# A transformer block on one core: VectorE's first sum placed earlier, two lower halves a set later, down blocks in another bank order, more lots masked by VectorE

**Profiler page.** How to read it: one execution, slowest core, us unless ns; L and a number is a source line. 1 busy time by engine, 2 the same in 40 slices (tenths; PEclk the granted TensorE clock), 3 DMA queues, 4 the chain that set the end, 5 groups by cost and what they waited for, 6 DMA issues and landing times.

```text
span 1597.0 us, 24894 instructions
## 1 busy us (share of the span) xinstructions
PE 1490.0 (93%) x9032; PEld 613.6 (38%) x9032; DVE 1120.8 (70%) x2151; ACT 872.7 (55%) x1444; POOL 798.2 (50%) x982
## 2 busy tenths in 40 slices
PE   4899999989999899899999899999999999999997
PEld 2333334333333333333333233444444444444443
DVE  5757855688766787756777657777677677767765
ACT  5345765666566567566667655552465155604441
POOL 4325754676675676666576535552355235421112
PEclk8999999999999999999999999999999999999999
DMA  5321242123332223321335642226121612161002
GB/s 185 93 54 33 62 93 54 28 76 100 85 95 77 84 66 94 98 55 26 100 98 160 188 98 83 82 87 171 50 89 47 159 50 100 37 145 40 14 1 79
DMA packets 149628, 133.26 MB, mean 83 GB/s; under 512 B 95617, under 2 KB 99713, under 8 KB 149249
## 3 DMA queue, kind: packets, MB, share of 16 engines
q1 hardware_dynamic: 149504, 131.67, 29.4%
HBM read 53.76 MB, written 31.46 MB: 53 GB/s over the span
## 4 chain that ended last, share of the span: by engine, by line
PE 71%; POOL 12%; DVE 7%; issue 5%; ACT 4%; DMA 0%; POOLq 0%; DVEq 0%; ACTq 0%
PE ps L1202 23%; PE ps L1098 16%; PE ps L1161 11%; PE ps L1243 7%; PE ps L1219 5%; PE ps L1135 5%; POOL pt L1823 4%; DVE mcol L1560 3%; PE ps L1111 2%; POOL rs L1723 1%; POOL pt L1814 1%; POOL stage L1807 1%; PE ps L1119 1%; ACT pt L1359 1%; PE ps L1228 1%
## 5 line engine op out<-in xcount | busy, mean ns | idle before, releaser
L1359 ACT ACTIVATE pt<-ps,nrm 128x512 f32<-128x512 f32 (+1 forms) x640 | 361.1, 645 | 227.0 <-PE ps L1135 200.5
L1560 DVE TENSOR_REDUCE mcol<-ps 128x1 f32<-128x512 f32 (+2 forms) x600 | 305.7, 576 | 148.6 <-PE ps L1119 74.8
L1823 POOL TENSOR_TENSOR pt<-pt 128x1024 f32<-128x1024 f32 x84 | 200.3, 2408 | 1.8 <-ACT pt L1359 1.8
L1161 PE MATMUL ps<-pt,v 128*32 128x512 f32 (+3 forms) x1536 | 188.4, 501 | 0.9 <-DVE rec L1592 0.9
L1814 POOL TENSOR_SCALAR_AFFINE_SELECT pt<-pt 128x256 f32<-128x256 f32 (+1 forms) x192 | 96.4, 509 | 167.6 <-ACT pt L1359 166.5
L1135 PE MATMUL ps<-qpack,kpack 98*128 98x512 f16 (+3 forms) x768 | 162.7, 334 | 14.7 <-DVE mcol L1560 11.1
L1161 PE MATMUL ps<-pt,ones 128*32 128x512 f32 (+3 forms) x1200 | 115.4, 476 | 33.5 <-POOL pt L1814 33.2
L1807 POOL TENSOR_TENSOR stage<-tq,stage 128x512 f16<-128x512 f32 x64 | 74.0, 1157 | 145.0 <-ACT tq L1332 144.9
L1202 PE MATMUL ps<-x2t,sw 128*128 128x512 f16 x512 | 131.5, 380 | 2.8 <-DVE yy L1678 2.8
L1202 PE MATMUL ps<-x2t,gu 128*128 128x512 f16 x512 | 131.6, 380 | 2.2 <-ACT part L1381 2.0
L1202 PE MATMUL ps<-x2even,gu 128*128 128x512 f16 x512 | 131.5, 380 | 1.7 <-DVE hf L1452 1.7
(11 more groups left out here) (163 smaller groups left out, 2592.7 us busy)
## 6 DMA issues: line engine op xcount, KB each, us to landing
qpack<-stage SPq DMA_DIRECT2D x192, 64.0 KB, 2.0
kpack<-stage SPq DMA_DIRECT2D x192, 64.0 KB, 2.0
xr<-in_x SPq DMA_DIRECT2D x32, 256.0 KB, 2.8
x1d<-xr SPq DMA_DIRECT2D x32, 256.0 KB, 2.4
x2d_t<-xh SPq DMA_DIRECT2D x32, 256.0 KB, 2.0
x1in<-x1d SPq DMA_DIRECT2D x32, 256.0 KB, 2.8
out_x<-yy SPq DMA_DIRECT2D x32, 256.0 KB, 2.1
xin<-in_x SPq DMA_DIRECT2D x24, 256.0 KB, 3.1
```

The source lines that it names most:

```text
L1161: mm = pe.matmul((DEN if kind == "den" else NUM)[rows, q0:512], heads, Pt[:, ks, h, at:at + 512 - q0], start=kb_ == (first_den(n, j) if ki ...
L1359: act.activation(Pt[:, PBUF[step], h, off:512], ps[:, BANK[job], off:512], ACT.Exp, scale=esc).then_inc(s_ex, 1)
L1560: mm = dve.tensor_reduce(mcol[:, n % 2, col:col + 1], scores, AX.X, ALU.max)
L1823: pool.tensor_tensor(Pt[:, 2, h:h + 2, :], Pt[:, 2, h:h + 2, :], Pt[:, PBUF[STEP[a[:3]]], h:h + 2, :], ALU.add).then_inc(s_sum, 1)
```

**Old kernel.**

| what | before |
|---|---|
| time, median of 3 runs | 1597.48 us (1596.71 to 1597.6) |
| the profiled execution | 1598.73 us, span 1597.0 us |
| granted TensorE clock, mean | 0.982 |
| TensorE busy | 1490.0 us, 93% |
| VectorE busy | 1120.8 us, 70% |
| ScalarE busy | 872.7 us, 55% |
| GpSimd busy | 798.2 us, 50% |
| TensorE and VectorE busy in 335 to 395 us | 55.02 and 50.04 of 60 us |
| TensorE and VectorE busy in 695 to 755 us | 58.66 and 34.53 of 60 us |
| TensorE and VectorE busy in 985 to 1140 us | 151.66 and 111.34 of 155 us |
| mean of one row maximum over 384 columns without a mask | 548 ns |

**Task.**

```python
# attention, 16 heads of 32
kqv = layernorm(x) @ Wqkv + bqkv
scores = einsum('bsnh,btnh->bnst', k, q) / sqrt(32)
scores = triu(scores) + -10000.0 * tril(ones, k=-1)
out = einsum('bnkq,bknh->bqnh', softmax(scores, axis=2), v) @ Wo + bo
x = x + layernorm(out)
# feed-forward, 512 -> 2048 -> 512, int32 weights
W = (wq - 128) * scale[:, None]            # gate, up and down
h = silu(layernorm(x) @ Wg.T) * (layernorm(x) @ Wu.T)
x = x + layernorm(h @ Wd.T)
```

**Modification.** Four things change. In the feed-forward part VectorE's first sum of a set (of bank 2) becomes a job of its own, pair_sum, placed right behind the preceding set's jobs and ahead of the row work that follows them. The order of the tiles, READY, becomes 2, 0, 3, 1; up_times_gate runs for all four behind the last sum, and the lower halves of the last two tiles come at the end of the next set. The down blocks at the end of a batch go through banks 3, 2, 0, 1 where they went through 0, 1, 2, 3. In the attention part the lots of all head groups may be masked by VectorE, where those of two groups in four could; with the bound on the other work of a step, 52 lots are.

```diff
--- before.py
+++ after.py
@@ -69,9 +69,10 @@
 PRODUCTS = (("s3", "t3", 3), ("s1", "t1", 2), ("a11", "b11", 0), ("s2", "t2", 1), ("a22", "t4", 3), ("s4", "b22", 2),
             ("a12", "b21", 0))
 TILES = ((0, 0), (1, 1), (1, 0), (0, 1))
-
-
-READY = (2, 3, 0, 1)
+BLOCKS = (3, 2, 0, 1)
+
+
+READY = (2, 0, 3, 1)
 PLACE = {tile: i + 1 for i, tile in enumerate(READY)}
 
 
@@ -340,7 +341,11 @@
                 here = rows.get(NS * NG + k, [])
                 plan += [("dev", "residual", job[1]) for job in here if job[0] == "dev2"]
                 plan += [("dev", DEV_FOR[job[0]], job[1]) for job in here if job[0] in DEV_FOR]
+                if k % 16 == 0:
+                    add(("pair_sum", b, g, m))
                 add(("ffn", b, g, m))
+                if k % 16 < 15:
+                    add(("pair_sum",) + ((b, g, 1) if m == 0 else (b, g + 1, 0)))
                 plan += [("woproj", t) for t, at in TAIL_WO.items() if at == k]
                 plan += [job for job in here if job[0] in HALVED]
                 plan += [job for job in here if job[0] not in HALVED + ("dev2", "wo_z")]
@@ -355,18 +360,18 @@
         if b + 1 < B:
             plan += [("load_x2", b + 1, u) for u in (2, 3, 0, 1)]
         assert not shown
-        plan += [("block", b, 0, 0), ("last_down", b), ("block", b, 0, 1)]
+        plan += [("block", b, BLOCKS[0], 0), ("last_down", b), ("block", b, BLOCKS[0], 1)]
         T = 2 * b
         plan += [("scale_out", T, 0), ("scale_out", T, 1), ("finish", T, 0), ("scale_out", T, 2), ("finish", T, 1),
-                 ("scale_out", T, 3), ("finish", T, 2), ("finish", T, 3), ("scale_out", T + 1, 0)]
-        for s in range(1, 4):
+                 ("scale_out", T, 3), ("finish", T, 2), ("finish", T, 3), ("scale_out", T + 1, BLOCKS[0])]
+        for before, s in zip(BLOCKS, BLOCKS[1:]):
             add(("block", b, s, 0))
             add(("scale_out", T + 1, s))
             if b + 1 == B:
-                add(("finish", T + 1, s - 1))
+                add(("finish", T + 1, before))
             else:
-                shown.append(("finish", T + 1, s - 1))
-        shown.append(("finish", T + 1, 3))
+                shown.append(("finish", T + 1, before))
+        shown.append(("finish", T + 1, BLOCKS[-1]))
     plan += shown
     return plan
 
@@ -455,7 +460,7 @@
         for part in range(4):
             count += 1
             DOWN_NO[job + (part,)] = count
-    elif job[0] == "block" and job[2:] != (0, 0):
+    elif job[0] == "block" and (job[2] != BLOCKS[0] or job[3]):
         count += 1
         DOWN_NO["block", job[1], job[2]] = count
 
@@ -537,7 +542,7 @@
 MASKED_BY_DVE, lot, work, quiet = set(), None, 99, False
 for job in PLAN:
     if job[0] == "step":
-        work, lot, quiet = 0, None, job[1] % 4 in (0, 3) and 0 < job[1] < NG - 3
+        work, lot, quiet = 0, None, 0 < job[1] < NG - 3
     elif job[0] == "mjob":
         lot = job[1:]
     work += WORK.get(job[0], 0)
@@ -1235,7 +1240,7 @@
                         e.wait_ge(s_hf, 4 * (8 * b + 7) + PLACE[0])
                     else:
                         e.wait_ge((None, s_u2, s_c12, s_c21)[s], ph)
-                    groups = range(8) if s else range(7, 8) if part else range(7)
+                    groups = range(8) if s != BLOCKS[0] else range(7, 8) if part else range(7)
                     for g in groups:
                         e.wait_ge(s_hl, 4 * (8 * b + g) + 4)
                         for half_ in range(2):
@@ -1243,7 +1248,7 @@
                                 mm = pe.matmul(ps[:, s, :], halves_of(b, g, (3, 1)[half_], p)[:, s * 128:(s + 1) * 128],
                                                WD[:, g + 8 * half_, :], start=g == 0 and half_ == 0 and p == 0,
                                                stop=g == 7 and half_ == 1 and p == 1)
-                    if s or part:
+                    if s != BLOCKS[0] or part:
                         mm.then_inc(s_dwn, 1)
 
         @block.scalar
@@ -1401,7 +1406,7 @@
                     else:
                         for tile in READY:
                             if TILES[tile][1] and b > 0:
-                                e.wait_ge(s_dwn, DOWN_NO["block", b - 1, 3])
+                                e.wait_ge(s_dwn, DOWN_NO["block", b - 1, BLOCKS[-1]])
                             elif TILES[tile][1] and g >= 4:
                                 e.wait_ge(s_wo, TOTAL["woproj"])
                             elif g >= 2:
@@ -1631,11 +1636,8 @@
                         e.wait_ge(s_sc, TOTAL["score"])
                         dve.tensor_tensor(SW[4][:, m, :, :], weights("a12", m), SW[2][:, m, :, :], ALU.subtract
                                           ).then_inc(s_sw, 1)
-                elif kind == "ffn":
-                    b, g, m = a
+                elif kind == "pair_sum":
                     ph = phase(*a)
-                    group = 8 * b + g
-                    summed = (sg, hf)[m]
                     if ph == 0:
                         attention_over(e)
                     else:
@@ -1643,27 +1645,30 @@
                     e.wait_ge(s_pr, 7 * ph + 2)
                     e.wait_ge(s_cp, 2 * ph + 1)
                     dve.tensor_tensor(part57[:], ps[:, 2, :], part7[:], ALU.add).then_inc(s_q, 1)
-                    if m == 0 and g > 0:
-                        lower_half_of_hidden(b, g - 1, 0)
-                        lower_half_of_hidden(b, g - 1, 1)
+                elif kind == "ffn":
+                    b, g, m = a
+                    ph = phase(*a)
+                    group = 8 * b + g
+                    summed = (sg, hf)[m]
                     e.wait_ge(s_pr, 7 * ph + 4)
                     e.wait_ge(s_cp, 2 * ph + 2)
                     dve.tensor_tensor(part16[:], ps[:, 1, :], part1[:], ALU.add).then_inc(s_u2, 1)
                     e.wait_ge(s_u2, ph + 1)
                     e.wait_ge(s_pr, 7 * ph + 5)
                     dve.tensor_tensor(summed[:, 2, :], ps[:, 3, :], part16[:], ALU.add).then_inc(s_c21, 1)
-                    if m == 1:
-                        up_times_gate(b, g, 2)
                     e.wait_ge(s_pr, 7 * ph + 6)
                     dve.tensor_tensor(summed[:, 3, :], ps[:, 2, :], part16[:], ALU.add).then_inc(s_c12, 1)
                     for t, at in TAIL_WO.items():
                         if at == ph:
                             output_projected(t)
                     if m == 1:
-                        for tile in (3, 0, 1):
+                        for tile in READY:
                             up_times_gate(b, g, tile)
                         for tile in READY[:2] if g < 7 else READY:
                             lower_half_of_hidden(b, g, tile)
+                    elif g > 0:
+                        for tile in READY[2:]:
+                            lower_half_of_hidden(b, g - 1, tile)
                 elif kind == "scale_out":
                     T_, s = a
                     if (T_, s) == (0, 0):
```

**Forecast.** From 985 us on TensorE runs nearly without a gap, so only its waits can be won; before that, masking matmuls come off TensorE. The sum was 1597.5 - 6 - 3.5 = 1588 us, 8 times in 10 between 1582 and 1595.

**Effect.** The kernel needs nearly the same time, 0.21% less.

| | before | changed |
|---|---|---|
| time, median | 1598.44 us (19 runs, 1595.01 to 1600.08) | 1594.76 us (19 runs, 1592.36 to 1596.13) |
| ratio to before | | 0.9979, 95% interval 0.9972 to 0.9986 |
| span of the profiled execution | 1597.0 us | 1593.0 us |
| granted TensorE clock, mean | 0.982 | 0.983 |
| TensorE, VectorE busy | 1490.0, 1120.8 us | 1482.3, 1137.5 us |

The changed kernel is faster by 0.21%, 3.7 us, where 9.5 us were forecast; the interval of the ratio leaves out 1. (Of before, 19 runs stand here beside the three of the first table.)

The account below looks back on a forecast made before the run.

Parts of the forecast that it names:

- the early sum: Feed-forward part from 985 us on: VectorE's first sum no longer queues behind row work, removing 1.9 us of TensorE waits.
- has room: Feed-forward part: VectorE, busy for 111 of 155 us, can afford to stand waiting in the early sum while row work could run.
- the list of waits: TensorE's waits from 985 us on: 2.8, 1.9, 1.9 and 1.2 us, 7.8 us in all, each met by the change.
- the down blocks: Feed-forward part: new block order removes TensorE's waits at a set's first product, 2.8 us, and at the first block, 1.9 us.
- the forecast of 6 us for the feed-forward part: From 985 us on: 6 us of the 7.8 us of TensorE's waits are won.
- the masks: Before 985 us: 22 more lots masked by VectorE take about 115 matmuls, 10 us, off TensorE; 3.5 us count.
- the main way in which the rest is given back: Before 985 us: TensorE waits 28.9 us for GpSimd, and time saved ahead of such a wait is given back in it.
- The gate as releaser: Feed-forward part from 985 us on: bank 0, released second of the four tiles, removes TensorE's 1.2 us wait for the gate.

**Why the prediction was wrong.**

**The main cause.** The change gained 3.7 us (1598.44 to 1594.76 us, ratio 0.9979) and not 9.5 us, because one of its four parts costs more than it saves: VectorE's first sum of a set (bank 2), placed ahead of the row work (residual sums and the statistics of rows). With that sum alone put back behind the row work, the changed kernel took 1589.38 us, 5.4 us less (4.8 us by the ratios). With that sum alone moved ahead, the kernel before took 1607.09 us, 8.5 us more by the ratio; there two lower halves still stood behind the sum as well. The other three parts together gained 8.9 us, near the 9.5 us forecast of all four.

**The step that failed** is the one that gave the early sum its 1.9 us and put its cost at nothing: that VectorE "stands waiting in that early sum while row work could run" but, being busy for 111 of 155 us, has room. A share of busy time says nothing about when an engine is late. VectorE works in the order in which it was given its jobs. In the changed kernel it stood 1.55 us idle, waiting for the set's second product, and the row work that had filled that gap came behind the sum, exactly between the first sum and the second. In one such set the second sum then came 4.94 us behind the set's first product; with the first sum put back it came at 3.65 us, as in the kernel before. Everything of the set hangs on the second sum: the two last sums, GpSimd's sum, the four gate products, ScalarE's halves, and behind them in ScalarE's own order its copy of bank 3, for which the next set's fifth product waits. From 952 us to the end of the first batch, TensorE's waits for the first sum fell from 3.5 to 1.1 us, and those for this copy grew from 2.0 to 6.2 us. The first batch, from the first product of the feed-forward part to its long run of block matmuls, has such row work in 11 of its 16 sets and went from 152.3 to 156.0 us.

**Where the 3.7 us of the first batch are.** All waits of TensorE in it grew from 6.7 to 8.8 us, 2.1 us. Behind the longest, of 2.02 us, its granted clock was at the lower level for a while, which cost another 1.7 us (last section). The forecast had no such term.

**What the list of waits left out.** The forecast read TensorE's waits from 985 us on, 7.8 us in all, but the first product of the feed-forward part starts at 952.1 us. Between the two stood another 4.4 us of waits, and 2.0 us of them, in three waits, were for the copy of bank 3. The path that the early sum made longer was thus at TensorE's limit already.

**A second delay on the same path** was not priced: the gate product of tile 2 had stood between the two last sums, and it now stands behind them. With it alone moved back, the changed kernel took 1592.86 us and the first batch 152.35 us; with it and the sum moved back 1588.90 us and 151.15 us; with the sum alone moved back 152.3 us. So each of the two costs the first batch about 1.2 us alone and both 4.85 us, of which 1.7 us are the lower clock. Over the whole kernel the late gate product costs some 0.6 us by the traces without the early sum, and 1.9 us with it.

**What held: the down blocks.** The forecast took them to remove the 2.8 us of waits at the first product of a new batch's sets and the 1.9 us at the first block. Alone in the kernel before they removed just these two lines and brought it from 1598.26 to 1591.31 us, 6.2 us by the ratio; the trace gives 5.9 us, 0.6 in the first batch and 1.77 in each later one. The mechanism was right and the term under-sized: a wait costs TensorE some 0.16 us more than the list of waits gives, since the list counts from the end of the last matmul, and without the wait the next matmul would have started 0.16 us before that end. That the forecast of 6 us for the feed-forward part is near what this one part gave is luck: it counted the other two waits in and this extra out. With all four parts the stretch from the first product to the end gained 0.8 us.

**What held: the masks.** Forecast were 22 more lots, about 115 matmuls, 10 us off TensorE, of which 3.5 us count. The traces show 128 matmuls and 11.0 us, and the masks alone brought the kernel before to 1594.78 us, ratio 0.9980, 3.2 us. The forecast named the main way in which the rest is given back: the wait of TensorE for GpSimd's masking of the probabilities grew from 33.2 to 38.4 us. The rest is not in waits alone: TensorE's busy time before the first product fell by 8.6 us and not by 11.0 us. VectorE's 128 more accumulator reads, at 141 ns each, held TensorE up little: its waits for masked lots grew from 1.7 to 2.8 us, while those for unmasked ones fell from 18.8 to 17.9 us.

**The gate as releaser.** The forecast's 1.2 us for bank 0, released second of four, did vanish (in the changed kernel no wait for a gate product is left behind 985 us). In the kernel with the first sum put back, TensorE waited for ScalarE's copy instead, and a batch took 152.38 us against 152.68 us with the blocks alone: 0.3 us, where the wait was listed with 0.4 us a batch. The new order of the tiles was not run by itself, so this is a difference of two traces.

**The sum.** 3.2 us in the attention part, -3.7 us in the first batch, 4.4 us in the other three and 0.1 us at the end give the 4.0 us of the two spans. Without the early sum the kernel takes 1589.38 us, 8.9 us below the kernel before beside it.

**VectorE beside GpSimd.** The late sum has a further cost, of which the traces show one case. The gate product of tile 2, with both inputs in SBUF, took 1.69 us when GpSimd's sum had started 0.12 us before it (983.90 us), and 0.75 us in the kernel where it started ahead of that sum; the one that reads PSUM and one SBUF tile took 0.74 us in the middle of GpSimd's work. With the first sum put back it took 1.01 us, and the four gate products together 3.96 us instead of 4.65 us. The Trainium skill, "SBUF — State Buffer", section "Who interferes with whom", says that a VectorE instruction with two SBUF inputs and a GpSimd instruction that reads SBUF contend, and that the order of issue decides which of them is held up. The traces agree: in the kernel where the product came first, a small GpSimd operation beside it took 0.75 us, where the same one took 0.27 us just before.

**What to carry to other kernels.**

An engine that takes its jobs in order has its idle time in certain places. Before a job that waits is moved forward, look at what fills the wait now: that work doesn't vanish, it goes behind the job, and here that was between two steps of the longest chain. Read from the timeline, and not from a mean busy share, how late each step of the chain is against the start of its set and whether its last consumer waits for it already; list the waits from the first instruction of the part on. And where four things change at once, take each one alone, since three of these brought 9 us and the fourth took more than half of it back.

**What the runs showed of the hardware.**

**The clock behind a wait.** A wait of TensorE of 2 us was followed by a drop of its granted clock. The changed kernel around the wait of 2.02 us (988.56 to 990.58 us); the columns are the stretch, its length, the busy time of TensorE, its weight loads, VectorE, ScalarE and GpSimd, TensorE's granted clock, the DMA share and GB/s:

```profile
988.00:990.50 2.50, 0.56 (x3) 0.06 (x1) 2.40 (x3) 1.99 (x5) 1.18 (x2) 1.00 0.00 0
990.50:992.00 1.50, 1.42 (x7) 0.66 (x8) 1.34 (x3) 1.50 (x5) 0.00 (x0) 0.94 0.00 0
992.00:994.00 2.00, 2.00 (x6) 0.66 (x5) 1.33 (x2) 2.00 (x4) 1.94 (x2) 0.50 0.02 4
994.00:996.00 2.00, 2.00 (x8) 0.79 (x7) 0.00 (x0) 1.34 (x4) 1.55 (x2) 0.69 0.34 129
```

Behind the wait the clock was for a while at the lower of its two levels, 0.50 of full speed in the stretch from 992 to 994 us, 1.2 instead of 2.4 GHz. Groups of four matmuls that otherwise start 0.86 us apart were up to 1.71 us apart (992.78 to 994.49 us), and the five groups from 990.58 to 996.59 us took 6.01 us where five take 5 x 0.86 = 4.3 us elsewhere. This wait thus cost 2.0 us and then 1.7 us more, in a first batch that grew by 3.7 us. It is the only such stretch in this batch, and in the kernel before and in those with one or both delays undone there is none; whether every execution of the changed kernel has it is not shown, as one was traced. In the kernel with the early sum alone a wait of 2.01 us at 1040.07 us was followed by the same (0.56 and 0.59 in the next two stretches of 2 us). In the kernel with the first sum put back, the longest wait behind 952 us, 1.59 us until 1028.39 us, was not followed by it: the groups of four matmuls behind it start 0.86 to 0.88 us apart. The length of the wait alone does not decide, though. In the attention part of the changed kernel waits of 2.18, 2.54 and 2.69 us, until 384.79, 549.90 and 675.63 us, were followed by no drop (1.00 in each of the next stretches of 2 us), while behind one of 3.58 us until 411.88 us the stretch from 412 to 414 us shows 0.50.

The Trainium skill, "TensorE: Matmul & The Clock Gate", section "What's actually happening", says that the gate has two states, 1.2 and 2.4 GHz, and that the engine's own activity decides between them; the 0.50 of 992 to 994 us agrees, and the values between the two are stretches that hold both.

**The real cost of a short wait.** At the first down block a wait listed with 0.48 us cost TensorE 0.64 us. A matmul of 512 columns has a duration of 0.38 us and the next one starts 0.22 us behind its start, so a wait also costs the overlap of the two, 0.16 us.
